# An attention block with feed-forward on eight cores: weights' low parts made four bias rows earlier by GpSimd, and the work around the last context in another order

## The diff under test

`POOL_WQK_AT` says after which bias row GpSimd makes the low parts of a group's query and key weights: rows 12 and 12, 22 and 26, 38 and 43 become 9 and 11, 18 and 22, 34 and 39. The load of group 3's weights moves from half-step 8 to 10. The last unit's inverse row sums are turned into the bank `ps_x`, no longer into `ps_ctx`. The output product is cut in two, the residual's part (`output_x`) and the rest. `hfull` has two buffers. After the last half-step all four engines have their work in another order.

```diff
--- before.py
+++ after.py
@@ -143,7 +143,7 @@
     bo, b2 = (put(at_wraw + i * 2 * KB, n, [P, D]) for i, n in enumerate(("bo", "b2")))
     x2 = put(at_mask, "x2", [P, NT, D])
     hn = put(at_stage, "hn", [P, D])
-    hfull = put(at_stage + 2 * KB, "hfull", [P, KT, P])
+    hfull = [put(a, f"hfull{r}", [P, KT, P]) for r, a in enumerate((at_stage + 2 * KB, at_probT + 16 * KB))]
     hT = [put(at_probT + p * 8 * KB, f"hT{p}", [P, KT, OWN], F32R) for p in range(2)]
     w_raw = [put(at_x[1] + r * 4 * KB, f"w_raw{r}", [P, 2, D]) for r in range(WRING)]
     w_part = [[put(a + p * 4 * KB, f"w_part{r}_{p}", [P, 2, D], F32R) for p in range(2)]
@@ -214,10 +214,13 @@
                 PROJ_AT[start + k] = (PROJ * a + i, k * PROJ_MM // n, (k + 1) * PROJ_MM // n)
 
     WQ_AT, WK_AT = {4: 2, 12: 3}, {7: 2, 15: 3}
-    POOL_WQK_AT = {1: (12, 12), 2: (22, 26), 3: (38, 43)}
+    POOL_WQK_AT = {1: (9, 11), 2: (18, 22), 3: (34, 39)}
     WO_AT, WO_LOAD_AT = 26, 23
     FIRST_O = UNITS - NT
     OUTPUT_AT = {2 * FIRST_O + 6: 0, 2 * FIRST_O + 8: 1}
+
+    def rb_bank(w):
+        return ps_ctx[:, P:2 * P] if w < UNITS - 1 else ps_x[:, 0:P]
 
     def on_act(s, half):
         return half == 0 or s % GH == 1
@@ -305,7 +308,7 @@
                     for s in range(GH * w + 2 * (g % 2), GH * w + 2 * (g % 2) + 2):
                         if s + RING < STEPS:
                             load_bias(s + RING)
-                if g in (2, 8):
+                if g in (2, 10):
                     load_wqk(2 if g == 2 else 3)
                 if WO_LOAD_AT <= g < WO_LOAD_AT + KT:
                     i = g - WO_LOAD_AT
@@ -386,10 +389,11 @@
             low_context(UNITS - 3)
             low_w(0)
             low_context(UNITS - 2)
+            low_context(UNITS - 1)
             low_w(1)
-            low_context(UNITS - 1)
             low_w(2)
             low_w(3)
+            pool.wait_ge(h_lo, NT)
             for t in range(NT):
                 pool.wait_ge(hn_done, t + 1)
                 pool.wait_ge(rows_loaded, 16 * 2)
@@ -467,9 +471,12 @@
                 pe.wait_ge(rinv_done, w + 1)
                 if w == 0:
                     pe.wait_ge(v_done, NK)
-                wait_if(pe, cn_done, w)
+                if w < UNITS - 1:
+                    wait_if(pe, cn_done, w)
+                else:
+                    pe.wait_ge(x2_done, 2)
                 for j in range(GH):
-                    tr = pe.matmul(ps_ctx[j * DH:(j + 1) * DH, P:2 * P], rinv[:, w % 2, j:j + 1].to_broadcast([P, DH]), ident[:], start=True, stop=True)
+                    tr = pe.matmul(rb_bank(w)[j * DH:(j + 1) * DH], rinv[:, w % 2, j:j + 1].to_broadcast([P, DH]), ident[:], start=True, stop=True)
                     tr.then_inc(rb_turned, 1)
 
             def context(w, tiles):
@@ -477,7 +484,10 @@
                 if 0 in tiles:
                     pe.wait_ge(pT_out[0], GH * (w + 1))
                     pe.wait_ge(v_done, NK)
-                    pe.wait_ge(rbT_out, w + 1)
+                    if w < UNITS - 1:
+                        pe.wait_ge(rbT_out, w + 1)
+                    else:
+                        pe.wait_ge(cn_done, w)
                 if NK // 2 in tiles:
                     pe.wait_ge(pT_out[1], GH * (w + 1))
                 for kt in tiles:
@@ -488,7 +498,7 @@
                 if NK - 1 in tiles:
                     mm.then_inc(pv_done, 1)
 
-            def output(t):
+            def output_x(t):
                 if t == 0:
                     pe.wait_ge(proj_lo, PROJ * NG)
                 elif t == 2:
@@ -496,10 +506,14 @@
                         pe.wait_ge(pT_out[half], STEPS)
                 else:
                     pe.wait_ge(x2_done, t - (t > 2))
+                if t == 3:
+                    pe.wait_ge(rbT_out, UNITS)
                 for kt in range(KT):
                     for part in range(2):
                         pe.matmul(ps_o[t][:, kt * P:(kt + 1) * P], xT[0][part][:, kt, t * P:(t + 1) * P], identr[:],
                                   start=(kt == 0 and part == 0), stop=False, skip_group_check=True)
+
+            def output(t):
                 pe.wait_ge(wo_lo, KT)
                 pe.wait_ge(c_lo, FIRST_O + t + 1)
                 for kt in range(KT):
@@ -582,6 +596,7 @@
                         pe.wait_ge(proj_lo, n)
                     project(n, lo, hi)
                 if g in OUTPUT_AT:
+                    output_x(OUTPUT_AT[g])
                     output(OUTPUT_AT[g])
                 if g == HALVES:
                     turn_h(0)
@@ -609,17 +624,19 @@
                                    start=(f == 0 and x + y == 0), stop=(f == FT - 1 and x == 1))
                 mm.then_inc(y_mm, 1)
 
+            turn_rb(UNITS - 1)
+            output_x(2)
+            context(UNITS - 1, range(NK))
             turn_h(1)
-            turn_rb(UNITS - 1)
             output(2)
-            context(UNITS - 1, range(NK))
+            output_x(3)
+            output(3)
+            turn_h(2)
             hidden(0, 0, EARLY_T)
             hidden(1, 0, EARLY_T)
-            turn_h(2)
-            output(3)
+            turn_h(3)
             hidden(2, 0, EARLY_T)
             hidden(3, 0, EARLY_T)
-            turn_h(3)
             for f in range(len(ps_u)):
                 hidden(f, EARLY_T, NT)
                 if f >= LAG:
@@ -847,12 +864,12 @@
             def low_h(t):
                 dve.wait_ge(h_hi, t + 1)
                 cols = slice(t * P, (t + 1) * P)
-                dve.tensor_tensor(hT[1][:, :, cols], hfull[:], hT[0][:, :, cols].bitcast(F32), ALU.subtract).then_inc(h_lo, 1)
+                dve.tensor_tensor(hT[1][:, :, cols], hfull[t % 2][:], hT[0][:, :, cols].bitcast(F32), ALU.subtract).then_inc(h_lo, 1)
 
             def affine_h(t):
                 dve.wait_ge(hT_ready, t + 1)
                 for kt in range(KT):
-                    dve.tensor_scalar(hfull[:, kt, :], ps_s[t][:, kt * P:(kt + 1) * P], g2[:, kt:kt + 1], beta2[:, kt:kt + 1],
+                    dve.tensor_scalar(hfull[t % 2][:, kt, :], ps_s[t][:, kt * P:(kt + 1) * P], g2[:, kt:kt + 1], beta2[:, kt:kt + 1],
                                       ALU.mult, ALU.add).then_inc(h_late, 1)
 
             for g in range(HALVES):
@@ -868,13 +885,15 @@
                     out_of(GH * w1 + 2 * half, 1)
                     if half == 1:
                         inverse(w1)
+                if g == HALVES - 1:
+                    finish_context(w3)
                 softmax_in(g, 2)
                 softmax_in(g, 3)
                 if g < 2:
                     add_bv(5 + g)
                 if w1 is not None:
                     out_of(GH * w1 + 2 * half + 1, 1)
-                if w3 is not None:
+                if w3 is not None and g < HALVES - 1:
                     finish_context(w3)
                 if g in PROJ_AT and PROJ_AT[g][2] == PROJ_MM:
                     low_proj(PROJ_AT[g][0])
@@ -887,17 +906,17 @@
             normalise_h(0)
             residual(1)
             out_of(STEPS - 2, 1)
+            finish_context(UNITS - 2)
             out_of(STEPS - 1, 1)
-            finish_context(UNITS - 2)
+            normalise_h(1)
             low_h(0)
-            normalise_h(1)
+            finish_context(UNITS - 1)
+            low_h(1)
             residual(2)
-            low_h(1)
-            finish_context(UNITS - 1)
             normalise_h(2)
-            low_h(2)
             residual(3)
             normalise_h(3)
+            low_h(2)
             affine_h(3)
             low_h(3)
 
@@ -1040,7 +1059,7 @@
             def rb_out(w):
                 act.wait_ge(rb_turned, GH * (w + 1))
                 wait_if(act, cn_done, w)
-                act.copy(rbT[:], ps_ctx[:, P:2 * P]).then_inc(rbT_out, 1)
+                act.copy(rbT[:], rb_bank(w)).then_inc(rbT_out, 1)
 
             def high_context(w):
                 a, t = divmod(w, NT)
@@ -1072,9 +1091,11 @@
 
             def affine_h(t):
                 act.wait_ge(hT_ready, t + 1)
-                wait_if(act, h_lo, t)
+                wait_if(act, h_lo, t - 1)
+                if t == 1:
+                    act.wait_ge(pv_done, UNITS)
                 for kt in range(KT):
-                    aff = act.activation(hfull[:, kt, :], ps_s[t][:, kt * P:(kt + 1) * P], ACT.Identity,
+                    aff = act.activation(hfull[t % 2][:, kt, :], ps_s[t][:, kt * P:(kt + 1) * P], ACT.Identity,
                                          scale=g2[:, kt:kt + 1], bias=beta2[:, kt:kt + 1])
                 aff.then_inc(h_aff, 1)
 
@@ -1083,7 +1104,7 @@
                     act.wait_ge(h_aff, t + 1)
                 if t == 0:
                     act.wait_ge(pv_done, UNITS - 1)
-                act.copy(hT[0][:, :, t * P:(t + 1) * P], hfull[:]).then_inc(h_hi, 1)
+                act.copy(hT[0][:, :, t * P:(t + 1) * P], hfull[t % 2][:]).then_inc(h_hi, 1)
 
             for g in range(HALVES):
                 half = g % 2
@@ -1122,22 +1143,22 @@
             root_h(0)
```

(12 more changed lines are left out.)

## The program it belongs to

```python
emb = silu(sin_emb(timestep)) @ W_ada + b_ada
scale, shift = jnp.split(emb[:, None, :], 2, axis=-1)
x = ln(src) * (1.0 + scale) + shift                  # 4 x 1024 x 512
q, k, v = heads(x @ Wq + bq), heads(x @ Wk + bk), heads(x @ Wv + bv)   # 16 heads of 32
scores = einsum('bhqd,bhkd->bhqk', q / sqrt(32), k) + attention_bias
scores = jnp.where(src_mask, -jnp.inf, scores)
probs = softmax(scores)
ctx = einsum('bhqk,bhkd->bhqd', probs, v)
x = x + (ctx @ Wo + bo)
h = ln(x) * g2 + beta2
ff = gelu2(h @ W1 + b1) @ W2 + b2                    # 512 -> 2048 -> 512
x = x + ff
# then each four features are turned by the angles theta and phi
```

## Where the time went without the edit

| | us |
|---|---|
| median of 3 runs (lowest to highest) | 374.58 (374.04 to 375.68) |
| the profiled execution's own time | 373.93 |
| its span, slowest core (all: 365.0 to 372.0) | 372.0 |
| busy: TensorE matmul | 329.1 (88%) |
| busy: VectorE | 222.7 (60%) |
| busy: ScalarE | 213.6 (57%) |
| busy: GpSimd | 175.9 (47%) |
| DMA | 53.2 MB, mean 143 GB/s |

### Its profile

One profiled execution on the slowest core, in us unless ns is written; L12 is line 12 of the kernel. 1 busy time (PEld: TensorE's weight loads), 2 busy tenths in 40 slices (PEclk: granted clock), 3 DMA queues, 4 the chain that ended last, 5 costly groups with the idle time before them and its releaser, 6 DMA issues.

```text
span 372.0 us, 7646 instructions; the slowest of 8 cores (365.0 to 372.0 us)
## 1 busy us (share of the span) xinstructions
PE 329.1 (88%) x2966; PEld 253.1 (68%) x2966; DVE 222.7 (60%) x540; ACT 213.6 (57%) x381; POOL 175.9 (47%) x111
## 2 busy tenths in 40 slices
PE   7989999898969994959999998894986999999994
PEld 7657876676647773636776676583776888888873
DVE  4694474867355775355778887552444566557457
ACT  3367673788454985454788898465234544553430
POOL 1028999578564997392798888031453000000000
PEclk9999999999888998798999999997998999999999
DMA  7999803565339775143667893301120132230002
GB/s 185 304 395 340 276 4 118 189 204 178 101 100 240 204 205 169 59 170 97 209 211 224 242 252 132 115 2 56 59 90 25 56 113 88 84 115 0 0 0 113
DMA packets 15443, 53.20 MB, mean 143 GB/s; under 512 B 1968, under 2 KB 1968, under 8 KB 15280
## 3 DMA queue, kind: packets, MB, share of 16 engines
q1 hardware_dynamic: 15408, 52.72, 45.4%
HBM read 51.67 MB, written 1.05 MB: 142 GB/s over the span
## 4 chain that ended last, share of the span: by engine, by line
PE 54%; POOL 16%; DMA 11%; DVE 9%; issue 5%; ACT 3%; SPq 1%; DVEq 0%; POOLq 0%; ACTq 0%
POOL row L370 11%; PE ps_pT L463 11%; PE ps_s L608 9%; DMA row<-in_bias 8%; PE ps_x L410 7%; PE ps_s L454 6%; PE ps_pT L599 6%; PE ps_ctx L486 5%; DMA wqk_raw<-in_wqk 3%; PE ps_x L599 3%; PE ps_ctx L599 3%; PE ps_x L507 2%; PE ps_ctx L472 2%; POOL wo L349 1%; POOL w_part L360 1%
## 5 line engine op out<-in xcount | busy, mean ns | idle before, releaser
L370 POOL TENSOR_TENSOR row<-row,maskneg 128x1024 f32<-128x1024 f32 x64 | 136.1, 2147 | 48.0 <-DMA row<-in_bias 46.1
L1032 ACT ACTIVATE row<-row,negmax 128x1024 f32<-128x1024 f32 x64 | 73.4, 1149 | 3.3 <-DVE negmax L801 2.7
L463 PE MATMUL ps_pT<-ident,row 128*128 128x128 f32 x512 | 72.4, 283 | 1.3 <-ACT probT L642 0.7
L463 PEld LDWEIGHTS ps_pT<-ident,row 128*128 128x128 f32 x512 | 55.6, 142 | 18.7 <-issue 15.6
L642 ACT COPY probT<-ps_pT 128x512 f32<-128x512 f32 x80 | 45.1, 585 | 29.1 <-PE ps_pT L463 28.0
L797 DVE CUSTOM_DVE_ANT_0 row<-ps_s,row 128x512 f32<-128x512 f32 x64 | 41.4, 686 | 29.4 <-PE ps_s L454 29.4
L801 DVE CUSTOM_DVE_ANT_0 row<-ps_s,row,half_max 128x512 f32<-128x512 f32 x64 | 45.0, 742 | 17.2 <-PE ps_s L454 17.2
L410 PE MATMUL ps_x<-xT,wqk 128*128 128x512 f32 x132 | 40.2, 438 | 17.0 <-POOL wqk L345 8.1
L608 PE MATMUL ps_s<-w_part,u 128*128 128x512 f32 x192 | 46.2, 390 | 0.2 <-DVE u L926 0.2
L608 PEld LDWEIGHTS ps_s<-w_part,u 128*128 128x128 f32 x192 | 35.8, 188 | 8.0 <-DVE u L926 0.7
L410 PEld LDWEIGHTS ps_x<-xT,wqk 128*128 128x128 f32 x132 | 24.5, 202 | 23.6 <-issue 18.0
(11 more groups left out here) (142 smaller groups left out, 413.6 us busy)
## 6 DMA issues: line engine op xcount, KB each, us to landing
row<-in_bias SPq DMA_DIRECT2D x64, 512.0 KB, 4.9
w_raw<-in_W SPq DMA_DIRECT2D x16, 512.0 KB, 3.3
xin<-in_x SPq DMA_DIRECT2D x4, 512.0 KB, 11.1
ada<-in_W_ada SPq DMA_DIRECT2D x4, 512.0 KB, 9.3
wqk_raw<-in_wqk SPq DMA_DIRECT2D x4, 512.0 KB, 7.9
wv_raw<-in_Wv SPq DMA_DIRECT2D x1, 1024.0 KB, 17.3
wo_raw<-in_Wo SPq DMA_DIRECT2D x4, 256.0 KB, 7.9
out<-out_sb SPq DMA_DIRECT2D x4, 256.0 KB, 2.0
```

What stands on the lines that cost most here:

```text
L370: pool.tensor_tensor(row[s % RING][:], row[s % RING][:], maskneg[:, un % NT, :], ALU.add).then_inc(mask_added, 1)
L463: tr = pe.transpose(ps_pT[half][:, m * P:(m + 1) * P], row[s % RING][:, kt * P:(kt + 1) * P], ident[:])
L1032: act.activation(row[s % RING][:], row[s % RING][:], ACT.Exp, scale=-1.0, bias=negmax[:, s:s + 1], accum_out=rowsum[:, un % 2, j:j + 1]).t ...
```

## Expected

The prediction took TensorE, busy for 88% of the span, to bound the kernel where the change acts. From 374.6 us it took 14 for the first place and 10.5 for the second: 350 us, 8 times in 10 between 344 and 359.

## Timing with the edit

The edit saved 9.0% of the run time.

| | before | after |
|---|---|---|
| median of 4 runs (lowest to highest), us | 375.13 (374.04 to 376.01) | 341.19 (340.42 to 342.38) |
| the profiled execution's own time | 373.93 | 342.38 |
| spans of the cores | 365.0 to 372.0 | 334.7 to 340.6 |
| mean granted clock of the cores | 0.955 to 0.970 | 0.992 to 0.999 |
| TensorE busy, slowest core | 329.1 (88%) | 318.4 (93%) |

The ratio is 0.910, with a 95% interval of 0.906 to 0.914: 33.9 us faster by the medians, where the prediction had 24.6. VectorE, ScalarE and GpSimd are busy as long as before (223.5, 213.8 and 176.5 us). TensorE, with the same 2966 matmuls, is busy 10.7 us less, because its matmuls take less time each, and it stands still less.

A forecast was written before the change was run, and what follows sets the result against it.

The forecast's parts named there:

- the first place: Projections of head groups 1 to 3, waiting for low parts of their weights: 14 counted of 18.5 us.
- That TensorE waited because low parts stood behind late bias rows: Projections of groups 1 to 3: GpSimd makes low parts only after late bias rows; waits of 7.3 and 6.7 us.
- That of 18.5 us only 14 would come: Projections' waits and lower clock: 14 of 18.5 us counted, as bias adds should then come close to binding.
- ScalarE's high parts would come last now and then: Half-steps 4, 7, 12 and 15: with low parts made earlier, high parts sometimes come last, but ahead of TensorE's need.
- The clock: Projection matmuls after a wait run at the lower clock, six taking 2.90 not 1.39 us: 1.5 us at three places, 4.5 us.
- The end, behind the last scores: Second place, last score to feed-forward loop: 8.2 us idle, 1.9 and about 2 us of clock; 10.5 of 12 counted.
- the discount: Counting less than the whole: 14 of 18.5 us at the first place, 10.5 of 12 us at the second.
- The slower side: GpSimd, waiting earlier for ScalarE's high parts, holds up bias rows and scores; about 378 us, chance of over 0.5% slower 0.02.

## Afterwards

### Why the prediction was right in its direction and missed the time

The main cause of the outcome is the first place: TensorE no longer waits for the low parts of the projections' weights, and the matmuls behind these waits no longer run at the lower clock. With GpSimd's places for the low parts moved (and the load of group 3's weights with them) and the end left alone, the spans of cores 0 to 3 became 19.9 us shorter than the kernel before's on the same chip (351.3 and 371.2 us; for the slowest of all cores 363.5 and 386.7 us). In the kernel with both changes the stretch from the first to the last scores is 19.8 us shorter on the mean of eight cores, of 31.9 us in all: TensorE stands still there for 13.6 us less and its matmuls take 6.3 us less. The order behind the last scores gave the other 12.1 us, 7.3 of standing still and 4.8 of faster matmuls; changed alone, it made the spans of cores 0 to 3 11.7 us shorter.

**That TensorE waited because low parts stood behind late bias rows: right.** Four waits of 2.7, 2.4, 3.6 and 4.9 us vanished when the places moved, with the end left as it was; when only the places of the last group of heads (group 3) moved, only its two waits vanished, and 12.6 of the 19.8 us came. What is left, 7.2 us, is that of groups 2 and 1 together; group 1's only wait was about 0.5 us. The load of group 3's weights, moved too, did nothing: with the load left where it was the stretch took 164.8 us, with it moved 164.9. GpSimd and TensorE around the third of these waits, kernel before, core 3 (start, us, engine, line, operation, idle before; L370 adds the mask to a row, L345 makes the low part of the query weights):

```profile
141.26 2.15 POOL L370 TENSOR_TENSOR row<-row,maskneg 128x1024 f32<-128x1024 f32 x1 [0.50 <-DMA row<-in_bias]
143.37 0.45 POOL L355 TENSOR_TENSOR ctx<-cn,ctx 128x128 fp32r<-128x128 f32 x1
143.78 2.12 POOL L370 TENSOR_TENSOR row<-row,maskneg 128x1024 f32<-128x1024 f32 x1
145.87 1.26 POOL L345 TENSOR_TENSOR wqk<-wqk_raw,wqk 128x512 fp32r<-128x512 f32 x1
```

```profile
147.27 2.90 PE L410 MATMUL ps_x<-xT,wqk 128*128 128x512 f32 x6 [3.58 <-POOL wqk L345]
```

A subtraction of 1.26 us stands behind each row set ahead of it, and TensorE starts as it ends. The Trainium skill (PSUM — Partial Sum Buffer, Engine vs sequencer instructions) says that GpSimd's queue is strictly first in, first out; this order agrees.

The chain that ended last in the kernel after shows what is in their place, a TensorE that goes from one product to the next (start, us, what):

```profile
130.70 1.02 PE ps_pT L467 x8
131.72 1.01 PE ps_ctx L496 x32
132.74 1.23 PE ps_pT L467 x8
133.97 1.39 PE ps_x L414 x6
135.35 0.90 PE ps_s L458 x8
```

**That of 18.5 us only 14 would come: this is the step that failed.** The prediction had 14.0 us of waits and 4.5 us of clock, and took a quarter off, because the bias adds would then come close to binding. The stretch gave 19.8 us. The adds did come close, and it cost nothing. Between 138 and 172 us of the kernel after TensorE is busy for all of the stretch, and GpSimd for 32.1 us of it:

```profile
138.00:172.00 34.00, 34.00 (x454) 25.07 (x450) 25.17 (x70) 27.06 (x53) 32.11 (x19) 1.00 0.70 202
```

(the columns are length, busy time and instructions of TensorE's matmuls, its weight loads, VectorE, ScalarE and GpSimd, clock, DMA share, GB/s). GpSimd has 2 us to spare, and it is ahead of its user: the rows that it masks in this stretch are ready 9.3 to 15.5 us before VectorE takes them up for the scores, so its own waits for rows, 22.8 us in all, reach nobody there:

```profile
POOL row L373 <- DMA row<-in_bias: 22.8, 27, 2.2
```

That ScalarE's high parts would come last now and then, but early enough for TensorE, was right: GpSimd waits for one on six of eight cores, 0.6 us at most. What was taken back stands at the end of the rows, where the lead has shrunk to 1.6 us on this core: the wait for the first output product's context grew from 0.3 to 0.8 us on the mean of eight cores, and to 3.0 us on this one.

**The clock: right in kind, too small.** The prediction put 1.5 us on each of three places, 4.5 us; the matmuls of the stretch take 6.3 us less, while the standing still, 14.0 us in the prediction, came at 13.6. The 1.5 us is 2.90 less 1.39, and the 1.39 is too short for a comparison, since it is a piece of a chain, cut where the matmul ahead ends: by the timeline the same six matmuls take 1.63 us at full clock. With 0.20 us on the scores behind them that place still comes to 1.5 us; the fourth place comes to 2.6 us. Filling the waits with turnings of the identity, which left the low parts as late as they were, made the spans of cores 0 to 3 4.9 us shorter, with some places still stretched. Over eight cores it differed: core 7 of the kernel before had all four places stretched and 188.7 us in this stretch, core 5 180.8 us.

Core 7's timeline behind the second wait (start, us, line, operation, idle before):

```profile
109.45 2.05 PE L410 MATMUL ps_x<-xT,wqk 128*128 128x512 f32 x4 [2.82 <-POOL wqk L341]
111.43 1.65 PE L454 MATMUL ps_s<-kp,qp 32*128 32x512 f32 x12
113.01 0.66 PE L472 MATMUL ps_ctx<-ident,rinv 128*32 128x128 f32 x8
113.60 1.87 PE L463 MATMUL ps_pT<-ident,row 128*128 128x128 f32 x8
```

At full clock these take 1.17, 0.97, 0.42 and 1.09 us, so 2.6 us were lost at one place. The Trainium skill (TensorE: Matmul & The Clock Gate, What's actually happening) says that the clock is gated and that activity opens the gate; the run with the filled waits agrees, with 1.66 us for the six matmuls behind the third wait that took 2.90.

**The end, behind the last scores: right in kind, and 1.6 us small, which is again the discount.** The prediction had 8.2 us of waits and 3.9 us of clock and counted 10.5 of these 12 us, since the vector work ahead of the last tile would stay a chain of much the same length; 12.1 came, 7.3 of standing still and 4.8 of clock. That the total meets the 12 us so closely is in part luck: the two terms miss by 0.9 us each way, a wait of 1.4 us that the prediction did not count (for the product that frees the context's bank, which VectorE now makes earlier in the last half-step) went too, and one for a normalised tile grew from 1.03 to 2.06 us. The wait that was not counted, kernel before:

```profile
PE ps_ctx L472 <- DVE cn L813: 1.4, 1, 1.4
```

TensorE in the kernel after, which answers to the waits of 4.76 and 3.46 us of before (start, us, line, operation, idle before):

```profile
233.48 1.95 PE L496 MATMUL ps_ctx<-probT,vst 128*32 128x128 f32 x64
235.37 0.66 PE L529 MATMUL ps_s<-ident,hn 128*128 128x128 f32 x4
235.78 2.99 PE L521 MATMUL ps_pT<-wo,ctx 128*128 128x512 f32 x12
238.61 1.00 PE L513 MATMUL ps_x<-identr,xT 128*128 128x128 f32 x8
239.45 2.99 PE L521 MATMUL ps_x<-wo,ctx 128*128 128x512 f32 x12
244.50 0.66 PE L529 MATMUL ps_s<-ident,hn 128*128 128x128 f32 x4 [2.06 <-DVE hn L862]
...
251.31 1.69 PE L614 MATMUL ps_pT<-hT,w_part 128*128 128x256 f32 x12
```

The last context now fills the first gap, both output products take 2.99 us, and the products of tiles 2 and 3 (251.31) follow with no wait. The chain of the last tile stayed, but it begins at the last output product, which now comes ahead of the first feed-forward products, and these cover it. Putting two of them back in front, in the changed kernel, cost about 4.5 us, so of 12.1 us some 4.5 come from that. How the rest divides between what was put in the first gap, the earlier product of VectorE and VectorE's and ScalarE's new orders was not tried.

**The slower side: did not happen.** It had GpSimd, sent earlier to wait for ScalarE's high parts, hold up bias rows. GpSimd's waits for them are 0.6 us at most, and with the places moved and the end left alone no wait of TensorE was new.

The time, 341.19 us, is 2.8 us under the range's lower end of 344. The first place gave 5.8 us more than was counted (4.5 of them are the discount; the rest is the clock term, 1.8 us too small, less 0.4 us of waits that did not go), the second 1.6 us. The medians differ by 33.9 us and the mean spans by 31.9; the other 2 us are of the size by which executions of one kernel differ, and nothing more is claimed for them.

### What to carry to other kernels

When an engine's list holds work that waits for a late arrival ahead of short work that another engine needs, count in rows or half-steps how far the short work stands behind its own arrival, and move it up by that; its price is the wait plus what the granted clock takes from the matmuls behind it, here 13.6 and some 6 us. Take a discount only where a trace shows an engine both full and not ahead of its user. Where a long chain of small steps leads to the last tile, start it first and put independent products behind its start, not in front of it.

### What the runs showed of the hardware that was not expected

VectorE's normalisation of a tile (128 x 512 float32, from and to SBUF) took 0.55 us by itself and 2.69 us beside two subtractions of GpSimd. Timeline of the kernel after, VectorE:

```profile
241.76 2.69 DVE L862 TENSOR_SCALAR hn<-x,mom,rstd 128x512 f32<-128x512 f32 x1
...
247.13 0.55 DVE L862 TENSOR_SCALAR hn<-x,mom,rstd 128x512 f32<-128x512 f32 x1
```

and GpSimd in the same stretch:

```profile
239.26 4.90 POOL L363 TENSOR_TENSOR w_part<-w_raw,w_part 128x1024 fp32r<-128x1024 f32 x2 [0.22 <-ACT w_part L1086]
```

GpSimd's two subtractions end at 244.16 us and the normalisation at 244.45 us, so it lasted until they were over; TensorE's wait of 2.06 us at 244.50 is this. The same stood in the kernel before, on the way to tile 2: the normalisation took 2.31 us and ended at 270.57 us, GpSimd's subtraction beside it at 270.29. The Trainium skill (SBUF — State Buffer, Who interferes with whom) describes a port pair that VectorE and GpSimd share: an instruction of VectorE in one of its 2-port modes, which `tensor_scalar` can enter, contends for it, and whoever issues first holds it for the whole instruction. The durations agree with it; which mode the normalisation ran in no trace shows, and no run here moved one of the two to test it.
